# The arm with the row maxima as a loop over the heads, with one head's queries copied to a fixed place

### Which function is being tuned?

```python
xn = _group_norm(xf, gn_w, gn_b)
qkv = jnp.einsum('oc,bct->bot', qkv_w, xn) + qkv_b[None, :, None]
qkv = qkv.reshape(b * HEADS, 3 * c // HEADS, T)
q, k, v = jnp.split(qkv, 3, axis=1)
weight = jnp.einsum('bct,bcs->bts', q * scale, k * scale)
weight = jax.nn.softmax(weight.astype(jnp.float32), axis=-1)
h = jnp.einsum('bts,bcs->bct', weight, v)
```

### Which lines change?

The arm becomes a hardware loop over the heads on TensorE and on VectorE. VectorE copies the head's queries into q_head, a fixed place in the sums' buffer, and TensorE takes its weights from there; the keys and the column of the maxima are addressed by the loop's register. One semaphore (max_q) is added, max_done starts at 2, and the other arm of VectorE raises max_q by H. The conditions of the branch stay as they were.

```diff
+        q_head = dacc[:, 0:2, :].rearrange("p j n -> p (j n)")
...
 # TensorE
             def row_maxima(it):
-                for n in range(H * TT):
-                    h, qt = divmod(n, TT)
-                    if n % (G * TT) == 0:
-                        for j in range(n // (G * TT) * 2, n // (G * TT) * 2 + 2):
-                            pe.wait_ge(stacked[0][j], it * TILE_DMAS + TILE_DMAS)
-                    if n >= 2:
-                        pe.wait_ge(max_done, it * H * TT + n - 1)
-                    for half in range(2):
-                        mm = pe.matmul(ps[:, 2 * (n % 2) + half, :], q_st[0:STACK, h, qt * P:qt * P + P],
-                                       k_st[0:STACK, h, half * HALF:half * HALF + HALF], start=True, stop=True)
-                    mm.then_inc(max_mm, 1)
-                pe.wait_ge(max_done, it * H * TT + H * TT)
+                for j in range(2 * HG):
+                    pe.wait_ge(stacked[0][j], it * TILE_DMAS + TILE_DMAS)
+                with pe.Fori(0, H) as h:
+                    pe.wait_ge(max_q, h + (it * H + 1))
+                    for qt in range(TT):
+                        pe.wait_ge(max_done, h * TT + (it * H * TT + qt + 1))
+                        for half in range(2):
+                            mm = pe.matmul(ps[:, 2 * (qt % 2) + half, :], q_head[0:STACK, qt * P:qt * P + P],
+                                           k_st[0:STACK, bass.ds(h, 1), half * HALF:half * HALF + HALF].bitcast(F32).rearrange(
+                                               "p o n -> p (o n)"), start=True, stop=True)
+                        mm.then_inc(max_mm, 1)
+                pe.wait_ge(max_done, it * H * TT + H * TT + 2)
                 pe.transpose(ps[:, 0, 0:P], mx, ident).then_inc(max_t_mm, 1)
...
 # VectorE
             dve.sem_inc(stored, STORES)
+            dve.sem_inc(max_done, 2)
...
                 with dve.Else():
                     dve.sem_inc(neg_mx_ready, 1)
+                    dve.sem_inc(max_q, H)
                     dve.sem_inc(max_done, H * TT)
...
             def row_maxima(it):
+                for j in range(2 * HG):
+                    dve.wait_ge(stacked[0][j], it * TILE_DMAS + TILE_DMAS)
                 dve.memset(mx[:, H * TT:], 0.0)
-                for n in range(H * TT):
-                    dve.wait_ge(max_mm, it * H * TT + n + 1)
-                    dve.tensor_reduce(mx[:, n:n + 1], two_banks(2 * (n % 2)), AX.X, ALU.max).then_inc(max_done, 1)
+                with dve.Fori(0, H) as h:
+                    dve.tensor_copy(q_head[0:STACK, :],
+                                    q_st[0:STACK, bass.ds(h, 1), :].bitcast(F32).rearrange("p o n -> p (o n)")).then_inc(
+                                        max_q, 1)
+                    for qt in range(TT):
+                        dve.wait_ge(max_mm, it * H * TT + h * TT + (qt + 1))
+                        dve.tensor_reduce(mx[:, bass.ds(h * TT + qt, 1)], two_banks(2 * (qt % 2)), AX.X,
+                                          ALU.max).then_inc(max_done, 1)
```

More of the change, by code:

```diff
@@ L236, in images @@
         no_max_seen = sem("no_max_seen")
+        max_q = sem("max_q")
         max_mm = sem("max_mm")
```

### What does the profiler show before the change?

One profiled execution on the slowest core, in us unless ns is written; L12 is line 12 of the kernel. 1 busy time (PEld: TensorE's weight loads), 2 busy tenths in 40 slices (PEclk: granted clock), 3 DMA queues, 4 the chain that ended last, 5 costly groups with the idle time before them and its releaser, 6 DMA issues. The chain is left out here.

```text
span 1633.2 us, 24021 instructions
## 1 busy us (share of the span) xinstructions
PE 1358.0 (83%) x9156; PEld 775.7 (47%) x9156; DVE 1193.0 (73%) x1970; ACT 925.8 (57%) x1226; POOL 60.8 (4%) x63
## 2 busy tenths in 40 slices
PE   4899989899989998999999999999999998211244
PEld 3436653565347633763376337643664364111124
DVE  5698669966986698769876898678866965577512
ACT  3684768566856685668566865687567844000002
POOL 2000000000000000000000000000000000000430
PEclk9999999999999999999999999999999998655557
DMA  4502460057005600461036204530354011300439
GB/s 142 130 1 54 109 176 1 27 117 194 2 27 114 173 27 28 91 164 58 27 78 148 87 1 105 133 102 1 96 116 127 1 41 38 121 0 0 144 73 361
DMA packets 62250, 140.29 MB, mean 86 GB/s; under 512 B 12832, under 2 KB 33056, under 8 KB 62128
## 3 DMA queue, kind: packets, MB, share of 16 engines
q1 hardware_dynamic: 52624, 106.88, 26.0%
q0 software_dynamic: 9504, 31.76, 6.1%
HBM read 36.06 MB, written 27.03 MB: 39 GB/s over the span
## 5 line engine op out<-in xcount | busy, mean ns | idle before, releaser
L818 ACT ACTIVATE probs<-ps 128x1024 f32<-128x1024 f32 x512 | 492.9, 1033 | 68.6 <-PE ps L512 63.9
L1200 DVE TENSOR_TENSOR dacc<-dacc,probs 128x1024 f32<-128x1024 f32 x320 | 368.6, 1220 | 0.0
L512 PE MATMUL ps<-q_st,k_st 97*128 97x512 f32 x1024 | 317.3, 430 | 18.4 <-issue 12.3
L512 PEld LDWEIGHTS ps<-q_st,k_st 97*128 97x128 f32 x1024 | 172.6, 189 | 240.1 <-ACT probs L818 171.6
L546 PE MATMUL ps<-probs,v_sb 128*32 128x512 f32 x2048 | 273.0, 605 | 0.0
L1169 DVE RECIPROCAL rec<-ps 128x512 f32<-128x512 f32 x32 | 107.5, 3358 | 56.7 <-PE ps L526 56.7
L1520 ACT ACTIVATE t_out<-rps 128x512 f32<-128x512 f32 x16 | 8.9, 595 | 218.2 <-PE rps L1508 195.0
L546 PEld LDWEIGHTS ps<-probs,v_sb 128*32 128x32 f32 x2048 | 44.0, 108 | 101.0 <-issue 82.3
L411 PE MATMUL ps<-xn_hi,w_hi 128*128 128x512 f32 x256 | 82.7, 404 | 8.9 <-DVE xn_lo L1109 8.3
L804 ACT ACTIVATE v_sb<-ps 128x512 f32<-128x512 f32 x64 | 38.1, 596 | 80.7 <-PE ps L419 80.1
L552 PE MATMUL ps<-h_sb,wp_sb 128*128 128x512 f32 x128 | 68.1, 670 | 18.5 <-DVE h_sb L1176 18.5
(11 more groups left out here) (214 smaller groups left out, 2073.8 us busy)
## 6 DMA issues: line engine op xcount, KB each, us to landing
q_st<-hi SPq DMA_DIRECT2D x256, 128.0 KB, 2.3
k_st<-hi SPq DMA_DIRECT2D x128, 128.0 KB, 2.3
q_st<-lo SPq DMA_DIRECT2D x128, 128.0 KB, 2.4
probs<-in_x POOLq DMA_DIRECT2D x8, 1024.0 KB, 5.3
k_st<-lo SPq DMA_DIRECT2D x64, 128.0 KB, 2.3
t_sb<-in_x POOLq DMA_DIRECT2D x8, 1024.0 KB, 5.3
t_rows<-t_tok SPq DMA_DIRECT2D x8, 1024.0 KB, 4.9
ln_rows<-t_sb SPq DMA_DIRECT2D x8, 1024.0 KB, 7.2
```

What stands on the lines that cost most here:

```text
L512: mm = pe.matmul(ps[:, 2 * (n % BANKS) + i, :], k_st[0:STACK + 1, h, kt * P:kt * P + P], q_st[0:STACK + 1, h, half * HALF:half * HALF + HA ...
L818: act.activation(probs[:, n % RING, :], two_banks(2 * (n % BANKS)), ACT.Exp, scale=QK_SCALE).then_inc(exp_done, 1)
L1200: ins = dve.tensor_tensor(acc, acc, probs[:, n % RING, :], ALU.add)
```

### How long did it take before?

| | before |
|---|---|
| median of the runs | 1633.82 us |
| the profiled execution's own time | 1635.04 us |
| its span | 1633.2 us |
| mean granted TensorE clock | 0.921 of full speed |
| TensorE matmuls busy | 1358.0 us (83%) |
| VectorE busy | 1193.0 us (73%) |
| ScalarE busy | 925.8 us (57%) |
| instructions in the span | 24021 |
| instruction queues (q8, q14) | 80 packets, 1.31 MB; 42 packets, 0.34 MB |

### What did the forecast say?

It took ScalarE to bound the stretch behind the jump. 1633.8 us less stalls of 4.2 + 0.9 + 2.7 = 7.8 us gave 1626.0 us; one small stall left gave 1627 us, 8 times in 10 between 1622 and 1635 us.

### Faster or slower?

The kernel now needs 0.51% less time.

The changed kernel takes 1626.1 us (median of 7 runs, 1619.5 to 1629.4 us); the kernel before took 1634.6 us beside it. The ratio is 0.9949, with a 95% interval of 0.9931 to 0.9968, and 0.51% of 1634.6 us is 8.3 us (the two medians lie 8.5 us apart).

A forecast was written before the change was run, and what follows sets the result against it.

The forecast's parts named there:

- The arm does not run; the change acts through the code jumped over.: Row-maxima arm: every image takes the other arm; TensorE jumps over eight looped steps instead of 64 unrolled; no size.
- VectorE's part is worth nothing.: VectorE's skipped arm: 64 reductions become eight and a copy, plus one semaphore increment per image run; no time assigned.
- TensorE's wait before the first scores is hidden by ScalarE.: Ordinary image, after the jump: TensorE waits 1.38 us, ScalarE has no gap, so a quicker jump gains nothing there.
- Three stalls of 4.2 + 0.9 + 2.7 = 7.8 us, all of late instructions, reach the end.: VectorE's idle before the gate maximum over 5.36 us, second, seventh and eighth image; late instruction fetch, 7.8 us in all.
- A short arm lands within what is already fetched.: Jump over the row-maxima arm: a short arm should keep the landing within fetched instructions; all three stalls gone, 1626.0 us.
- One small stall left is likeliest, 1627 us; with none, 1626.0 us.: Stalls behind the branch: one small one stays, 1627 us; faster by over 0.2% had chance 0.57.
- The other side: Taken jumps still discard fetched instructions; three more images stall 4.2 us each, 1646 us; slower by over 0.2%: 0.11.

### Why was the prediction right, and where one term was not?

The main cause: TensorE no longer waits for instructions behind the branch. The change rewrote an arm that no image runs, and so cut what TensorE jumps over from 261 instructions to 83. TensorE's instructions are fetched in blocks of 256, and a jump across a block's end starts the fetch of the block behind the one where it lands. Before, two of seven jumps landed 8 and 16 instructions before the end of a block whose successor was not there yet. TensorE paused 2.50 and 2.01 us, and the lower clock behind the pauses made it more. VectorE's first instruction behind the branch is the gate maximum (line 1324 of the kernel before), which waits for TensorE; its idle time before it gathers these delays. It fell from 45.2 to 36.9 us over seven images, 8.2 us, and the kernel from 1634.6 to 1626.1 us. With TensorE's skipped code alone made as long as before in the changed kernel, it took 1634.4 us and the two pauses stood in the same two images.

- *The arm does not run; the change acts through the code jumped over.* Right. The traces have no row of the arm, before or after.
- *VectorE's part is worth nothing.* The prediction gave it no term. With VectorE's arm unrolled again the kernel took 1625.0 us. VectorE idles 5 us behind its own jump anyway.
- *TensorE's wait before the first scores is hidden by ScalarE.* Right for the images without a stall: in the third this wait went from 1.38 us to 1.29 us, and VectorE's idle before the gate maximum from 5.34 to 5.25 us.
- *Three stalls of 4.2 + 0.9 + 2.7 = 7.8 us, all of late instructions, reach the end.* The sum reached the end, 8.2 us in the trace and 8.3 us in the times. One term had the wrong cause: the 0.9 us of the seventh image came with no pause behind the landing, but with a granted clock of 0.50 for two microseconds after an idle of 1.65 us. It was no property of the long jump either: the other kernels with long arms had 5.2 to 5.4 us in that image where they did not stall. That this term too was gone in the trace of the changed kernel is therefore luck, and with it a part of the sum's closeness. The other two terms are partly clock. After the 2.50 us pause TensorE ran at 0.50, and 16 transposes took 3.62 us in place of 1.91 us. With the long arm put back into the changed kernel, the eighth image lost 1.1 us, not 2.7 us: the pause was 1.49 us in place of 2.01 us, and the clock stayed at 1.00.
- *A short arm lands within what is already fetched.* The outcome is right, but the prediction had no rule for which jumps stall: it put the stalls down to the length of the jump. With the jumps of the second to eighth image 306 instructions long, and each landing 122 before a block's end, nothing stalled and the kernel took 1628.0 us.
- *One small stall left is likeliest, 1627 us; with none, 1626.0 us.* None was left. The forecast was one microsecond above the 1626.1 us for that reason. That 1626.0 us is met to 0.1 us is luck: the prediction started from 1633.8 us, and the kernel before took 1634.6 us beside the changed one.
- *The other side: each jump discards what was fetched and only the places shift, 1646 us with three more stalls.* Half of this holds. The places do decide: with the arms left long and the code moved by 132 instructions, one stall of 3.7 us stood in the fifth image instead of two in others, and the kernel took 1632.2 us. With the code moved by 54 instructions both old stalls went, but one jump passed over a whole block of 256 and TensorE idled 5.04 us, and the kernel took 1633.3 us. With every jump passing over a whole block it took 1663.6 us, and with every landing 122 instructions before a block's end 1628.0 us, at nearly the same length of code. But a jump over 83 instructions can't come into either case: it never passes over a whole block of 256, and where it enters the next block, over 170 instructions are left in it. Where it stays in its block, the next one is there: the fifth image of the changed kernel landed 6 instructions before an end without a stall (5.20 us before the gate maximum). That discarded code is fetched again at each jump is not borne out, as the kernel with every landing 122 before an end shows.

What stays open: how long a landing in a newly entered block must be from its end to cost nothing. 42 instructions cost nothing (in the fourth image of the kernel whose code was moved by 54), 16 cost 1.1 to 2.7 us; nothing between was measured. The landing 8 before an end was seen in three traces (9.57, 9.21 and 9.05 us before the gate maximum); the kernel built to have it in every image missed the place.

### What carries over to other kernels?

Code that never runs still costs when it lies between a branch and its target: look behind each taken branch for an idle released by issue that comes in some repetitions and not in others. Then count the engine's instructions, to see whether the jump crosses the end of a block of 256 and how far before the next end it lands, or whether it passes over a whole block. Keep a skipped arm of a busy engine well under 256 instructions (83 here), by a loop if need be; its own speed matters little when it is rare. A difference of 2% can come from where the code stands alone (1663.6 us against 1628.0 us here), so an edit of a program with long skipped arms should be judged by its stalls, not by its time alone.

### What did the runs show of the hardware?

- A branch's record on TensorE lasted 0.20 to 0.23 us where source and target stood in one block and 0.31 to 0.42 us where one block's end lay between them. Where a whole block was passed over it lasted 3.3 to 4.2 us.
- Where the target is there but not the block behind it, the next instruction came 3.2 to 3.7 us after the landing in five stalls of three kernels, though the fetch of 16 KB itself took 1.2 to 1.7 us. In the kernel before the fetch ran beside the copies that stack the queries and keys.
- A stall of instructions can bring the granted clock down with it: 0.50 from 220 to 224 us in the kernel before, so that 2.50 us of pause cost 4.2 us. In one execution of before the clock also fell to 0.50 behind 1.65 us of idle; in the kernel with the long arm put back it stayed at 1.00 behind a pause of 1.49 us.
